# Reordering score tiles, maxima and weighing in a four-layer graph attention kernel

## The edit

Only the order of the instructions changes, on two engines. On TensorE a step's two score tiles now come one behind the other, then two maxima, then attended values and row sums together, then the other maxima and the other jobs of the small slots. On VectorE all maxima and other jobs of the step come ahead of the weighing of the step before.

```diff
 # TensorE, phase(b, g, first, last)
                     score(b, g, s, 0)
-                    for j in maxima[0:1]:
-                        do_job(b, j)
                     score(b, g, s, 1)
-                    for j in maxima[1:2]:
+                    for j in maxima[0:2]:
                         do_job(b, j)
...
                     if s >= LAG:
                         attend(b, g, s - LAG)
-                    for j in maxima[2:4]:
-                        do_job(b, j)
-                    if s >= LAG:
                         sum_probs(b, g, s - LAG)
-                    for j in maxima[4:] + others:
+                    for j in maxima[2:] + others:
                         do_job(b, j)
 # VectorE, phase(b, g, first, last)
                     for j in maxima[:2]:
                         do_job(b, j)
+                    for j in maxima[2:] + others:
+                        do_job(b, j)
                     if s > 0:
                         weigh(b, g, s - 1)
                     if s == 3 and not (first or is_l0 or g == 1):
                         recip(b - 1, 3)
-                    for j in maxima[2:] + others:
-                        do_job(b, j)
```

## What the kernel has to compute

```python
logits = einsum('bhnd,bhmd->bhnm', q, k) / sqrt(32)
# L0: + (2 adj - 1), then weights * (0.25 + 0.75 adj)
# L1: + a_n + c_m + b + log(adj + 1e-9)
# L3: + log(clip(adj, 1e-8))
attn = softmax(logits, axis=-1)
out = einsum('bhnm,bhmd->bhnd', attn, v)
# then residual; in L0 and L3 a projection and a layer norm, in L0 a feed-forward net
```

## Where the time went without the edit

| | before |
|---|---|
| median of the timed runs | 6748.92 us |
| profiled execution, span | 6736.4 us |
| TensorE matmul busy | 5477.8 us (81%) |
| VectorE busy | 4572.6 us (68%) |
| GpSimd busy | 3631.6 us (54%) |
| ScalarE busy | 2552.6 us (38%) |
| TensorE's mean granted clock | 0.906 |

### Its profile

How to read it: one execution, slowest core, us unless ns; L and a number is a source line. 1 busy time by engine, 2 the same in 40 slices (tenths; PEclk the granted TensorE clock), 3 DMA queues, 4 the chain that set the end, 5 groups by cost and what they waited for, 6 DMA issues and landing times. The chain is left out here.

```text
span 6736.4 us, 82377 instructions
## 1 busy us (share of the span) xinstructions
PE 5477.8 (81%) x26368; PEld 2766.3 (41%) x26368; DVE 4572.6 (68%) x5682; ACT 2552.6 (38%) x3028; POOL 3631.6 (54%) x2045
## 2 busy tenths in 40 slices
PE   6888888888888867888888888577788888888886
PEld 3353443534344443333333333466533333333332
DVE  6756567575756527777777776365477787778784
ACT  2433334242433413434343434354333333443343
POOL 2535446273635624766666667300036766677667
PEclk7989999998989988999999999788889998999998
DMA  3112111121212012221323122232322222222220
GB/s 97 51 39 67 44 49 53 40 57 48 61 31 65 27 43 67 68 73 53 84 61 84 49 77 61 73 107 84 94 62 69 62 63 63 80 56 67 62 77 26
DMA packets 269703, 419.70 MB, mean 62 GB/s; under 512 B 63234, under 2 KB 161922, under 8 KB 269314
## 3 DMA queue, kind: packets, MB, share of 16 engines
q1 hardware_dynamic: 269314, 414.47, 22.1%
HBM read 225.59 MB, written 35.13 MB: 39 GB/s over the span
## 5 line engine op out<-in xcount | busy, mean ns | idle before, releaser
L1247 POOL TENSOR_TENSOR L_probs<-L_probs,L_edge_t 128x1024 f32<-128x1024 f32 x768 | 1952.6, 2542 | 1895.5 <-ACT L_probs L842 1895.5
L1006 DVE TENSOR_REDUCE L_max_part<-L_small 128x1 f32<-128x512 f32 x2880 | 1896.3, 683 | 1055.8 <-PE L_small L565 1049.3
L842 ACT ACTIVATE L_probs<-L_big 128x1024 f32<-128x1024 f32 x1536 | 1505.6, 1024 | 1332.0 <-PE L_big L595 1331.2
L1052 DVE TENSOR_TENSOR L_probs<-L_probs,L_edge_t 128x768 f32<-128x768 f32 x768 | 1558.7, 2031 | 169.6 <-ACT L_probs L842 169.6
L565 PE MATMUL L_small<-L_k_stack,L_q_stack 96*128 96x512 f32 (+1 forms) x2880 | 1282.6, 485 | 391.8 <-DVE L_max_part L1006 362.9
L595 PE MATMUL L_big<-L_q_stack,L_k_stack 98*128 98x512 f32 (+1 forms) x3072 | 1094.6, 451 | 46.2 <-issue 25.9
L565 PEld LDWEIGHTS L_small<-L_k_stack,L_q_stack 96*128 96x128 f32 (+1 forms) x2880 | 546.7, 201 | 1264.9 <-DVE L_max_part L1006 1029.3
L1251 POOL TENSOR_TENSOR L_probs<-L_probs,L_edge_t 128x256 f32<-128x256 f32 x768 | 949.4, 1236 | 5.5 <-ACT L_probs L842 5.0
L609 PE MATMUL L_pv<-L_probs,L_v 128*32 128x512 f32 x6144 | 870.1, 639 | 98.3 <-POOL L_probs L1251 67.6
L615 PE MATMUL L_rowsum<-L_probs,ones 128*32 128x512 f32 x6144 | 851.8, 626 | 0.0
L595 PEld LDWEIGHTS L_big<-L_q_stack,L_k_stack 98*128 98x128 f32 (+1 forms) x3072 | 585.4, 209 | 376.3 <-issue 215.8
(11 more groups left out here) (119 smaller groups left out, 4932.9 us busy)
## 6 DMA issues: line engine op xcount, KB each, us to landing
L_adj<-in_adj SPq DMA_DIRECT2D x384, 256.0 KB, 2.7
L_q_stack<-L_split_hi SPq DMA_DIRECT2D x384, 128.0 KB, 2.4
L_k_stack<-L_split_hi SPq DMA_DIRECT2D x384, 128.0 KB, 2.4
L_adj<-in_adj SPq DMA_DIRECT2D x64, 512.0 KB, 3.6
L_q_stack<-L_split_lo SPq DMA_DIRECT2D x192, 128.0 KB, 2.4
L_k_stack<-L_split_lo SPq DMA_DIRECT2D x192, 128.0 KB, 2.4
L_recip_bc<-recips_by_row SPq DMA_DIRECT2D x96, 256.0 KB
x_after_L<-L_y SPq DMA_DIRECT2D x40, 512.0 KB, 3.0
```

Of the source, the lines that this page charges most:

```text
L842: act.activation(probs[:, slot, t, :, :].rearrange("p h n -> p (h n)"), big_slot()[:, :], ACT.Exp).then_inc(exp_done, 1)
L1006: dve.tensor_reduce(max_part[:, h * NC + c, mh:mh + 1], tile[:, :], AX.X, ALU.max).then_inc(max_taken, 1)
L1052: dve.tensor_tensor(pr, pr, et[:, mc, None, nh * HALF + POOL_COLS:(nh + 1) * HALF].to_broadcast([P, 2, HALF - POOL_COLS]), ALU.mult).then_ ...
L1247: pool.tensor_tensor(pr, pr, et[:, mc, None, nh * HALF:(nh + 1) * HALF].to_broadcast([P, 2, HALF]), ALU.mult).then_inc(probs_ready[0], 1)
```

## Measured

New time over old: 1.0175, so slower.

The changed kernel takes 6866.02 us (median of 4 runs, 6845.47 to 6873.93) against 6748.59 us for the kernel before (median of 4 runs): 1.0175 times as long, 95% interval 1.0158 to 1.0192. It is slower by 117 us.

The account below looks back on a forecast made before the run. The prediction took TensorE to set the pace in the attention phases, where it waits on VectorE for two small PSUM slots. 6748.9 - 290 + 40 = 6499, so it predicted 6500 us, range 6360 to 6680.

Parts of the forecast that it names:

- The step that failed: Attention phases, attended values and row sums directly after two maxima: some 2 us of TensorE work while VectorE empties both slots.
- The term that was mis-sized: TensorE's waits in the attention phases: 290 us back from old waits, some 40 us given back for new ones.
- The 290: TensorE's waits before maxima's scores and edge transposes: 60% of 480 us in the changing phases comes back, 290 us.
- The 40: Some 40 us lost to new waits on the weighing and at each phase's end, where turned maxima come ahead.
- If it takes 1 us it is hidden: Late weighing, needed by the next step's attended values: hidden behind TensorE's work at 1 us, not at 2.7 us.
- A weighing at the step's end mostly misses GpSimd: VectorE's late weighing should mostly start before GpSimd has its next probabilities and be short; mean before 2.03 us.
- The rival that was named: Late weighing still collides with GpSimd, attended values wait about 0.9 us in some 570 steps: about 6800 us; slower 0.12.

## Looking back

### Why the prediction was wrong

The forecast was a faster kernel, 6500 us, and it came out slower, at 6866 against 6749. Of the change's two halves, VectorE's gained time, and TensorE's took it back.

**The main cause.** The change put the row sums directly behind the attended values on TensorE, ahead of the third and fourth maximum. With just these two maxima put back between them, and all the rest of the change kept, the kernel took 6625 us: about 240 us less than the changed one, and 0.982 times the time before (0.979 to 0.985). With a maximum put back between the two score tiles instead, it took 6849. Row sums behind attended values close a ring through two engines: VectorE weighs, TensorE makes attended values and then row sums, scores a tile for the next maximum, VectorE takes two maxima, and only then weighs again. One turn was 4.99 us in a step with four maxima; with two maxima ahead of the row sums the 1 us of row sums ran beside VectorE's maxima, and the same step took 4.29 us, with no idle time before TensorE's matmuls. (Over steps 3 to 13 of 40 phases the difference is 2823 - 2647 = 176 us, 0.4 us a step.)

The ring is not all of it. With the two maxima put back, TensorE's idle time fell by 450.0 - 288.8 = 161 us before the attended values, where the ring shows, and by 429.2 - 317.3 = 112 us before the maxima's scores and the edge transposes. That second part fits a queue at the two small PSUM slots through which maxima and edge transposes pass: behind the row sums a step's remaining maxima and an edge transpose follow in a row. No run takes the two parts apart.

**Where the net loss stands.** A phase has 16 steps, 0 to 15. Against the kernel before, the changed kernel is, over 40 of the 48 phases, 68 us longer in steps 0 to 2 and 84 us in step 15, and 15 us shorter in steps 3 to 13. VectorE's new order alone loses 29 and 76 us in the same places, but gains 194 us in between; with TensorE's new order beside it that gain is gone.

**The step that failed.** The prediction saw attended values and row sums as "some 2 us of TensorE work in which VectorE can empty both slots". VectorE did empty them, in about 1.3 us, and then had nothing to take until TensorE was through with the row sums: it stood 1.29 us in such a step, and its idle time before maxima rose from 1055.8 to 1588.6 us. That idle time is no loss in itself, but the weighing now stood behind the third and fourth maximum, these behind TensorE's row sums, and TensorE's next attended values behind the weighing. The prediction looked at which waits go away, and not at the new ring.

**The term that was mis-sized.** It expected 290 us back from the waits before scores and edge transposes and 40 us lost to new waits. The first were 634.5 us and became 429.2, so 205 us came back (of the 565.1 us that a maximum had ended, which the prediction counted from, 226). The new wait, before the attended values, went from 98.3 to 450.0 us: 352 us, nine times the 40. 352 - 205 = 147 us more idle time in these three lines, less 25 us of busy time, gives 122; the profiled execution is 125 us longer. The 290 was of the right size for VectorE's half: with VectorE's new order alone these waits fell by 634.5 - 305.4 = 329 us. The 40 was too small even there, as the attended values then waited 282.9 - 98.3 = 185 us more.

**"If it takes 1 us it is hidden".** So the prediction said of the late weighing. In the changed kernel it was not: a weighing of 0.95 us was still followed by 0.41 us of idle TensorE in the next step of the same stretch. With two maxima between attended values and row sums, one of 1.45 us was hidden.

**What was right.** A weighing at the step's end mostly misses GpSimd: its mean fell from 2031 to 1492 ns, and the share of 0.95 us weighings (under 1.1 us) rose from 18% to 57%. With VectorE's new order alone the kernel took 6626 us, 0.984 times the time before (0.980 to 0.987), and steps 3 to 13 of 40 phases became 2838 - 2644 = 194 us shorter.

**The rival that was named** put the other side at 6800 us, through attended values that wait 0.9 us a step because the weighing collides with GpSimd. The wait came, but with shorter weighings, not longer ones, and not evenly: of its 352 us some 125 fall on steps 3 to 13 of 40 phases (0.3 us a step), 140 on steps 0 to 2 and 61 on step 15. Its sum does not come out either: 0.9 us in 570 steps are 513 us, so 6800 needs some 460 us of waits to go at the same time, more than the 362.9 us before the maxima's scores that it leaves to be relieved.

**What misled after the result.** In the changed trace the first weighing of a phase takes 5.2 us beside four GpSimd operations, and TensorE stands 4.8 us behind it. With that weighing put back after the first two maxima the kernel took 6867 us, no less: the wait before the attended values fell by 118 us and those before maxima and edge transposes rose by 125. With step 14's weighing also put back ahead of the turned maxima it took 6836, so the place of that weighing is worth about 31 us; step 15 still took 490 us in the 40 phases, against 438 before the change.

**What stays open.** What else step 15 loses was not tried. TensorE's order alone, with VectorE weighing in mid-step, took 6871 us. There the attended values do not wait more (91.0 us); the idle time before scores and edge transposes rises to 436.8 + 291.8 us, 94 us more, and TensorE's busy time by 39 us at a mean granted clock of 0.886 against 0.906. That three maxima and an edge transpose in a row then queue for two slots is argued, not shown; no run took it apart, nor the lower clock.

### What to carry to other kernels

Before an instruction is moved in one engine's program, follow the ring it would stand in: from the wait it is meant to relieve, through the other engine, back to itself, and add up what is then serial. Work that nobody waits for in the same step (here the row sums) belongs where another engine needs that time, not directly behind the work it resembles. And when a change reorders two engines, time each half alone: here they were worth -124 and +121 us, and together not the sum but +117.

### What the runs showed of the hardware

A weighing takes 0.95 us where GpSimd lets it. Where GpSimd works on its own weighings it lasted up to 5.20 us in the changed kernel's rows shown, and ended 5849.38 - 5848.57 = 0.81 us after the last of four GpSimd operations. The Trainium skill, page "SBUF — State Buffer", section "SBUF: two separate sides", says that a VectorE operation with two SBUF inputs and a GpSimd operation that reads SBUF contend for a shared port pair under an exclusive lock: whichever starts first has it for its whole instruction, and the other fully blocks. The trace agrees that the one waits for the other, with 0.95 against 5.20 us. It does not agree that the earlier start decides: by the profile's starts the weighing began 0.73 us before the first GpSimd operation ended, and three more, which started later, ran ahead of it. Of the 372 weighings of the changed trace during which a GpSimd operation ended, 335 got in after one. What decides that was not tried.
